# Attention row sums: accumulated by TensorE in PSUM instead of by VectorE in float32

## The edit

The pair add is done for each head by itself (512 columns), right behind that head's exp or mask. The float32 accumulator on VectorE, its first copy and its copy to bf16 go. Instead, every pair sum goes through a ones matmul that accumulates in the PSUM row of the head, two steps after it was formed, between the weighted sum and the scores of that head.

```diff
@@ -668,7 +668,7 @@
                         s_exp = {0: {}, 1: {}}
                         t_cmb = {0: {}, 1: {}}
                         v_mask = {0: {}, 1: {}}
-                        v_pair = {}
+                        v_pair = {0: {}, 1: {}}
                         inj = {}
                         for kk, fn in inject:
                             inj.setdefault(kk, []).append(fn)
@@ -694,8 +694,12 @@
                                     mm(ps[AVB[hp]][:, :],
                                        vtok[:, j * 512 + kvh * 128: j * 512 + (kvh + 1) * 128],
                                        pslot(j % 2, hp), j == 0, j == K_QC - 1)
+                                    if k >= 3 and k % 2 == 1:
+                                        wait("tensor", "V", v_pair[hp][k - 2])
+                                        mm(ps[LB[hp]][0:1, :], ones1[:, :],
+                                           pslot(2, hp), k == 3, False)
                                     if k == K_QC:
-                                        wait("tensor", "V", v_pair[k - 1])
+                                        wait("tensor", "V", v_pair[hp][k - 1])
                                         mm(ps[LB[hp]][0:1, :], ones1[:, :],
                                            pslot(2, hp), False, True)
                                 if k < K_QC:
@@ -713,7 +717,7 @@
                                         gwait("scalar", gd.get(f"pb_all{hp}"))
                                     if k >= 2:
                                         wait("scalar", "V",
-                                             v_pair[k - 1 if k % 2 == 0 else k - 2])
+                                             v_pair[hp][k - 1 if k % 2 == 0 else k - 2])
                                     s_exp[hp][k] = act(
                                         pslot(k % 2, hp), ps[SBK[hp]][:, :], AF.Exp,
                                         bias=biasB[:, wb_ * 2 + hp: wb_ * 2 + hp + 1],
@@ -729,44 +733,14 @@
                                             ALU.mult, inc=True)
                                     else:
                                         v_mask[hp][k] = None
-                            if k % 2 == 1 and k < K_QC:
-                                if not v_mask[1][k]:
-                                    wait("vector", "S", s_exp[1][k])
-                                v_pair[k] = vop(
-                                    "tensor_tensor", pbt[:, 2048:3072],
-                                    pbt[:, (k % 2) * 1024:(k % 2) * 1024 + 1024],
-                                    pbt[:, ((k - 1) % 2) * 1024:((k - 1) % 2) * 1024 + 1024],
-                                    ALU.add, inc=True)
-                            if k % 2 == 0 and 2 <= k <= K_QC - 2:
-                                if k == 2:
-                                    vop("tensor_copy", lacc[:, :], pbt[:, 2048:3072])
-                                else:
-                                    vop("tensor_tensor", lacc[:, :], lacc[:, :],
-                                        pbt[:, 2048:3072], ALU.add)
-                                if k == K_QC - 2:
-                                    if hg < 7:
-                                        stg = [attno[:, (2 * hg + 2 + i) * 512:
-                                                     (2 * hg + 3 + i) * 512]
-                                               for i in range(2)]
-                                        v_stg = vop("tensor_copy",
-                                                    attno[:, (2 * hg + 2) * 512:
-                                                          (2 * hg + 4) * 512],
-                                                    lacc[:, :], inc=True)
-                                    else:
-                                        stg = [rBq[0][:, :], rBq[1][:, :]]
-                                        gwait("vector", gd.get("rBq0"))
-                                        gwait("vector", gd.get("rBq1"))
-                                        vop("tensor_copy", stg[0], lacc[:, 0:512])
-                                        v_stg = vop("tensor_copy", stg[1],
-                                                    lacc[:, 512:1024], inc=True)
-                            if k == K_QC - 1:
-                                wait("tensor", "V", v_stg)
-                                mm(ps[LB[0]][0:1, :], ones1[:, :], stg[0], True, False)
-                                mm(ps[LB[1]][0:1, :], ones1[:, :], stg[1], True, False)
-                                t_row = tinc()
-                                if hg == 7:
-                                    gd["rBq0"] = ("T", t_row)
-                                    gd["rBq1"] = ("T", t_row)
+                                    if k % 2 == 1:
+                                        if not v_mask[hp][k]:
+                                            wait("vector", "S", s_exp[hp][k])
+                                        v_pair[hp][k] = vop(
+                                            "tensor_tensor", pslot(2, hp),
+                                            pslot(k % 2, hp),
+                                            pslot((k - 1) % 2, hp), ALU.add,
+                                            inc=True)
                             for fn in inj.get(k, ()):
                                 fn()
                         for fns in prei.values():
```

## What the kernel has to compute

```python
q = _rmsnorm((x @ Wq).reshape(b, s, 16, 128), q_gamma)
k = _rmsnorm((x @ Wk).reshape(b, s, 4, 128), k_gamma)   # repeated for 4 query heads each
scores = jnp.einsum('bqhd,bkhd->bhqk', q, k) * 128 ** (-0.5)
scores = jnp.where(causal, scores, jnp.finfo(scores.dtype).min)
attn = jax.nn.softmax(scores, axis=-1)                  # exp / row sum
out = jnp.einsum('bhqk,bkhd->bqhd', attn, v).reshape(b, s, 2048) @ Wo
```

## Where the time went without the edit

| | |
|---|---|
| time, median of 3 runs (lowest, highest) | 6652.29 us (6487.63, 6678.77) |
| profiled execution, its time | 6487.63 us |
| profiled execution, span of the slowest core | 6485.8 us |
| TensorE busy | 4443.7 us (69%) |
| VectorE busy | 2015.4 us (31%) |
| ScalarE busy | 1698.8 us (26%) |
| granted TensorE clock, mean of that core | 0.752 |
| granted clock in attention, 3250 to 4100 us | 0.64 |

### One profiled run, no edit

How to read it: one execution, slowest core, us unless ns; L and a number is a source line. 1 busy time by engine, 2 the same in 40 slices (tenths; PEclk the granted TensorE clock), 3 DMA queues, 4 the chain that set the end, 5 groups by cost and what they waited for, 6 DMA issues and landing times.

```text
span 6485.8 us, 55065 instructions; the slowest of 8 cores (6458.2 to 6485.8 us)
## 1 busy us (share of the span) xinstructions
PE 4443.7 (69%) x15713; PEld 1527.3 (24%) x16024; DVE 2015.4 (31%) x3099; ACT 1698.8 (26%) x2511; POOL 294.0 (5%) x231
## 2 busy tenths in 40 slices
PE   4556535555555656656656666639999699999998
PEld 1111111111111111111111111114444334444433
DVE  2332334433444334444244444341111200111000
ACT  3233223312444134455135555301010000010000
POOL 0000000000000100000100000000000000000000
PEclk8656656566565756555766666769999899999999
DMA  4111031144110521010711010365556787666697
GB/s 85 52 46 33 26 52 17 17 59 64 15 20 1 82 42 13 7 13 1 110 13 14 7 13 1 40 113 40 39 40 46 99 80 62 39 38 38 47 77 72
DMA packets 670609, 271.08 MB, mean 42 GB/s; under 512 B 541286, under 2 KB 611942, under 8 KB 670318
## 3 DMA queue, kind: packets, MB, share of 16 engines
q0 software_dynamic: 598576, 147.86, 30.8%
q1 hardware_dynamic: 71742, 119.68, 6.6%
HBM read 532.77 MB, written 33.57 MB: 87 GB/s over the span
## 4 chain that ended last, share of the span: by engine, by line
PE 47%; DVE 19%; ACT 19%; DMA 7%; issue 7%; DVEq 1%; ACTq 1%; SPq 0%; POOLq 0%
PE ps L112 35%; PE lacc L112 12%; ACT pbt L124 11%; DVE pbt L132 5%; DMA wofc<-wo 4%; ACT xnn L124 3%; ACT rowb L124 3%; DVE lacc L132 3%; DVE rowb L132 2%; DVE xnn L132 2%; DVE xtmp L132 1%; ACT rlrow L124 1%; DMA x1f<-x1s 1%; DVE rlB L132 1%; DVE outt L132 1%
## 5 line engine op out<-in xcount | busy, mean ns | idle before, releaser
L124 ACT ACTIVATE pbt<-ps,biasB,rall 128x512 bf16<-128x512 f32 x1280 | 995.1, 777 | 860.4 <-PE ps L112 428.9
L112 PE MATMUL ps<-pbt,vtok 128*128 128x512 bf16 x1237 | 667.0, 539 | 621.5 <-ACT pbt L124 318.6
L112 PE MATMUL lacc<-fuse,dbuf 128*128 128x512 bf16 x3010 | 693.4, 390 | 113.6 <-DVE outt L132 99.5
L112 PE MATMUL ps<-xn,gbuf 128*128 128x512 bf16 x3012 | 692.7, 380 | 83.6 <-DVE xn L132 80.4
L112 PE MATMUL ps<-qhat,khat 128*128 128x512 bf16 x1268 | 712.4, 566 | 34.4 <-DVE pbt L132 12.9
L112 PE MATMUL ps<-xn,ubuf 128*128 128x512 bf16 x3010 | 689.8, 379 | 3.3
L124 ACT ACTIVATE gact<-ps,gs_sb 128x512 bf16<-128x512 f32 x192 | 132.0, 687 | 1613.4 <-PE ps L112 1613.4
L132 DVE SCALAR_TENSOR_TENSOR fuse<-ps,us_sb,gact 128x512 bf16<-128x512 f32 x192 | 144.1, 751 | 1184.9 <-PE ps L112 1184.9
L112 PEld LDWEIGHTS ps<-pbt,vtok 128*128 128x128 bf16 x1280 | 133.3, 104 | 1465.6 <-issue 1459.0
L112 PE MATMUL ps<-attno,wofc 128*128 128x512 bf16 x1002 | 296.9, 460 | 188.2 <-DMA wofc<-wo 172.5
L112 PEld LDWEIGHTS lacc<-fuse,dbuf 128*128 128x128 fp8e4 x3072 | 305.4, 100 | 501.6 <-issue 163.4
(11 more groups left out here) (105 smaller groups left out, 2888.1 us busy)
## 6 DMA issues: line engine op xcount, KB each, us to landing
xtt<-xT SPq DMA_DIRECT2D x128, 256.0 KB, 2.9
wqhg<-wq POOLq DMA_DIRECT2D x32, 1024.0 KB, 9.8
wofc<-wo POOLq DMA_DIRECT2D x64, 512.0 KB, 10.2
gbuf<-gw POOLq DMA_DIRECT2D x48, 512.0 KB, 10.0
ubuf<-uw POOLq DMA_DIRECT2D x48, 512.0 KB, 16.6
dbuf<-dw POOLq DMA_DIRECT2D x32, 768.0 KB, 20.1
xtt<-xq SPq DMA_DIRECT2D x64, 256.0 KB, 8.2
x1s<-x1t SPq DMA_DIRECT2D x64, 256.0 KB, 6.3
```

Source lines behind the costliest of these rows:

```text
L112: eng.matmul(o, l, r, start=st, stop=sp))
L124: eng.activation(out=o, in_=i, func=f, **kw).then_inc(sem["S"], 1))
```

## Forecast, written ahead of the run

No engine was taken as full; the order of exps, matmuls and joint pair add binds attention. Gains of 90, 13, some 40 and 10 to 20 us sum to about 160: 6487 less 160 is 6330 us, range 6190 to 6480.

## Measured

The kernel now needs 3.7% less time.

The change makes the kernel faster: ratio 0.9629 to the kernel before, 95% interval [0.9614, 0.9645], or about 6251 us against 6489 us (medians of 4 of 12 executions and of 5 of 12). On core 6 the exps run from 933.3 us to 3878.6 us, where they ran from 941.5 us to 4137.4 us before: 250.6 us less, so the gain lies in attention and the output projections between its chunks.

The account below looks back on a forecast made before the run.

Parts of the forecast that it names:

- Pairs of key blocks without a mask: Attention loop, no mask: 192 pairs of key blocks win 0.47 us each, 90 us.
- the query work: Query work of the next heads, where TensorE waits 3.29 us behind a long add: about 1.2 us in 28 passes, some 40 us.
- pairs under the mask: Attention loop under the mask: 128 pairs, ordered by the mask, win 0.1 us each, 13 us.
- the staging: Waits for staging: 10 to 20 us won.
- this is what lies on the path: Attention loop: ACT idles 1.01 us for the joint pair add; head 0's add can now run under head 1's exp.
- off the path: VectorE in attention: most of the time taken off it, 256 float32 adds of 1233 ns and casts, bound nothing.
- the slower pace: TensorE's slower pace, no mask: two key blocks took 4.80 us and would take 4.66, so 0.14 us is won.
- the faster: TensorE's faster pace, no mask: two key blocks took 4.41 us and would take 3.5 to 3.7, 0.8 us won.
- One ones matmul costs 0.38 us at the slower pace.: Head's chain: an added ones matmul costs 0.38 us, the distance between matmul starts at TensorE's slower pace.
- The strongest way to the other side: 512 ones matmuls in the head's chain cost 195 us, nothing else won: 6490 us or near 6530; slower had chance 0.05.

## Afterwards

### Why the prediction was right, and which of its terms were mis-sized

The direction and the range held: forecast 6330 us (6190 to 6480), measured about 6251, a gain of about 240 us where 160 were forecast. The main cause of the outcome is that the pair add is made for each head alone and no longer over both heads at once (the joint add): with that half of the change only, the kernel took 6342 us against 6499, 156 us less. With the accumulation already on TensorE the same half is worth 365 us (6616 to 6251). Taking the float32 accumulation off VectorE wins about as much as the first figure again, 154 us (6188 us with 512 of the ones matmuls left out), and the ones matmuls give 63 to 69 us back. The order matters: accumulation on TensorE with the joint add kept made the kernel 2% slower (6616 us).

That the sum came near has luck in it, as the terms missed in both directions. Pairs of key blocks without a mask were to bring 90 us and brought 61; the query work was to bring 40 and brought 31, not counting what it lost without a mask; pairs under the mask were to bring 13 and brought 41; the staging, which is the accumulator's copy to bf16 for its ones matmul, was to bring 10 to 20 and the end of the head groups brought 76. Below, a pair is two key blocks, and a plain one has no query work of the next heads in it and is neither the first nor the last of its head group.

- *Each second key block the exps wait 1.01 us for the joint add, and this is what lies on the path.* Right without a mask. With the pair add split and nothing else, a plain pair without a mask fell from 4.61 to 3.54 us, four exps without a wait, while the long float32 adds still ran under them.
- *Most of the VectorE time that goes was off the path.* Only there: taking the long adds and the copy away won nothing in plain pairs without a mask (3.54 to 3.56 us), but 0.38 us in each plain pair under it, 0.77 in each pair with query work under it and 2.14 in each last pair.
- *Plain pairs win 0.14 us at the slower pace and 0.8 at the faster, half of the time each.* 77 plain pairs won 0.60 us each (4.61 to 4.01). The 91 with query work won nothing (8.78 to 8.81), and 24 first ones won 0.73. At the faster pace it was 0.5, not 0.8, as the ones matmul in each head's chain had been left out of that figure: it puts the scores 0.62 us behind the weighted sum instead of 0.22. And the paces didn't stay half and half: the granted clock in these pairs rose from 0.75 to 0.95, nearly all 2.4 GHz. With the split alone it was 0.99, without a matmul more and with TensorE's waits shorter.
- *One ones matmul costs 0.38 us at the slower pace.* Too low. Between the weighted sum and the scores it sets the scores back by 0.68 us at 1.2 GHz (1.06 us from start to start where it was 0.38, medians of core 6 after) and by 0.40 us at 2.4 GHz (0.62 for 0.22). Between two matmuls with 128 weight columns the next weights load at the start of the one before; around the matmul with one weight column they load 0.31 us later at 2.4 GHz, at its own start. The Trainium skill, "TensorEngine Tiling (Array Packing)", section "Key Properties", says that changing the tiling mode drains TensorE. The trace agrees with that if a weight load of one column is such a change, which no run here shows by itself. That the time belongs to the change of width and not to the narrow matmul is seen in the kernel before, in the query work of core 6 at 1.2 GHz, where two one-column matmuls follow each other:

```profile
3662.84 0.08 PEld L112 LDWEIGHTS ps<-qsq,statq 128*1 128x1 bf16 x1
3663.22 0.63 PE L112 MATMUL ps<-qsq,statq 128*1 128x512 bf16 x1
...
3663.78 0.61 PE L112 MATMUL ps<-pbt,vtok 128*128 128x512 bf16 x1
...
3664.18 0.63 PE L112 MATMUL ps<-qhat,khat 128*128 128x512 bf16 x1
...
3664.61 0.63 PE L112 MATMUL ps<-pbt,vtok 128*128 128x512 bf16 x1
...
3665.04 0.63 PE L112 MATMUL ps<-qhat,khat 128*128 128x512 bf16 x1
```

The second narrow one starts 0.38 us behind the first (which starts at 3662.84), with its weights loaded early; the wide one behind it starts 0.56 us later, though the exp that it reads had ended at 3660.66. The Trainium skill, "TensorE: Matmul & The Clock Gate", section "Wait — 56ns, not 53.3ns?", gives 215.7 ns start to start for back-to-back matmuls of 512 columns at 2.4 GHz and 426.7 ns at 1.2. The trace agrees: 0.22 us, and at 1.2 GHz 0.43 us where they queue up (3664.18, 3664.61, 3665.04). The 0.38 us of the forecast is the distance of the first two behind a wait.

- *128 pairs under the mask win 0.1 us each.* Too low. The 60 plain ones won 0.67 us (5.93 to 5.26), 41 us in all. At 1.2 GHz there is no gain: on the eight cores, plain pairs wholly at that level took 5.96 us before (408 of them) and 6.11 after (22), as the 0.45 us that the split and the accumulation's removal win there (5.51 us with 512 ones matmuls left out) are eaten by the ones matmuls. The gain is the level: the granted clock is 0.54 before and 0.90 after, and a pair wholly at 2.4 GHz takes 5.07 us. With the split alone it is 0.65, with the accumulation gone as well 0.67, with the ones matmuls 0.90. The forecast had taken the pace of these pairs from before the change.
- *The query work wins 1.2 us in 28 passes or more, 40 us.* Near in sum, 29 us, but under the mask alone (31 us); without a mask the long add's absence (0.16 us) and the split (0.27) are eaten by the ones matmuls (0.46).
- *Staging waits bring 10 to 20 us.* This is the term that was furthest off: the end of the head groups brought 76 us, 2.7 us for each of 28. TensorE's wait for the copy is 35 us in all before; what the forecast has no term for is that in VectorE's queue the last long add and the copy, 2.66 us, stand ahead of the last two mask multiplies, on which the weighted sums wait. Put on the kernel with the split alone, the copy made two blocks earlier and that add left out brought the last pair from 13.25 to 10.97 us.
- *The strongest way to the other side, the ones matmuls in the chain with nothing else won.* It is real where the joint add is kept: idle ones matmuls alone cost the kernel before 156 us. In the change they cost 63 to 69 us net. Moved ahead of the wait for the exp they cost nothing in plain pairs (3.54 us without a mask where leaving them out gives 3.56), and the kernel takes 6131 us.

Not settled: some 35 us of the gain of the core that was read lie outside the pairs counted here. Of these 22 show as a shorter wait for the output projection's weights; the cores of the kernel before differ by as much, and what shortens it wasn't tried. Why ones matmuls lift the clock of the plain mask pairs from 0.67 to 0.90 in the change and only from 0.54 to 0.65 in the kernel before wasn't tried either.

### What to carry to other kernels

When two streams alternate on three engines, join nothing that both have to wait for: one add over both heads is cheaper on VectorE (692 ns for two of 425) and cost 1.01 us of waiting each time. Work that is moved to a half idle engine is free only where that engine waits anyway: the same ones matmuls cost 63 to 69 us between exp and scores, and nothing in plain pairs ahead of the wait. And ask of each long instruction what stands behind it in its own queue: a float32 add of 1.23 us was harmless under exps, and together with the copy, another 1.23 us, it cost 2.1 us in front of the last masks.

### What the runs showed of the hardware

- A matmul with one weight column between two full ones costs more than one of its size: it adds 0.40 us between its neighbours at 2.4 GHz, where one more full matmul adds 0.22 us. The price is paid at the change of width, in both directions: from 128 weight columns to one or back the next matmul starts 0.31 us later at 2.4 GHz and 0.52 to 0.56 at 1.2; two one-column matmuls in a row start 0.22 and 0.38 us apart (medians of core 6, before and after).
- The granted clock rose in attention in every kernel here that gave TensorE more matmuls or shorter waits, but a higher clock isn't a faster kernel. With idle ones matmuls it rose from 0.63 to 0.69 in attention and the time rose by 156 us; with the waits closed by the split it rose to 0.68 and the time fell by 156 us.
- Under the mask the ones matmuls nearly paid for themselves: with them in each head's chain the plain mask pairs ran at 0.90 and took 5.26 us, without them at 0.67 and 5.21 us, and with them out of the chain at 0.92 and 4.78 us.
